# A sparse graph layer with norm: end matrices built after the stream, four tiles summed wholly at the end, wider norm groups, and x scaled on ScalarE

### Which function is being tuned?

```python
A = adj + jnp.eye(N)                       # adj: 4096 x 4096, zeros and ones, about 2 ones in a row
dinv = rsqrt(A.sum(axis=1))
A = A * dinv[:, None] * dinv[None, :]
h = concatenate([x[:2048] @ weightr, x[2048:] @ weightd])   # x: 4096 x 256
y = leaky_relu(A @ h + bias, 0.01)
out = layernorm(x + y)                     # over the 256 columns
```

### What was edited?

Tiles 24 to 27 leave the early sums: all three of their segments are summed in the end phase, as those of 28 to 31 were. The order of the pairs in the end phase is spelled out, with the four pairs that have three segments placed among the others. The matrices (`spread`) of the early sums are built as soon as a batch's lists are there and each has a place of its own, and all 48 matrices of the end phase are built before its first ending, in the two raw buffers that the stream has left. The norm's reciprocal roots are taken for groups of four pairs, with the last three groups smaller. ScalarE multiplies x by the root of the degree in place, 18 tiles in the stream and 14 after it, and VectorE adds a pair in one instruction. ScalarE makes all diagonals. TensorE's broadcast of the overflow mark moves behind the first four sums of the end phase, and GpSimd's last degrees move ahead of one gather.

```diff
--- before.py
+++ after.py
@@ -27,21 +27,21 @@
 LIST_LAG = 6
 TABLE_LAG = 3
 RING = 24
-S_RING = 20
 DIAGS = 12
 Y_BUFS = 8
 AFTER = 3
 Z_PAIRS = 8
 U_AHEAD = 2
-S_AHEAD = 12
-FULL_AT = 16
+FULL_FROM = 24
+X_EARLY = 9
+END_GROUPS = ((0, 1, 2, 12), (3, 4, 5, 13), (6, 7, 8, 14), (15, 9), (10,), (11,))
 
 
 def make_plan():
 
     lists_at = [BATCH * (R // BATCH) + LIST_LAG for R in range(TILES)]
     table_at = [(STARTS[s] + WIDTHS[s]) // P + TABLE_LAG - 1 for s in range(NS)]
-    todo = {R: [0, 1] for R in range(0, TILES, 2)}
+    todo = {R: [0, 1] for R in range(0, FULL_FROM, 2)}
     order, visits = [], []
     for t in range(TILES):
         now, seen = [], []
@@ -55,11 +55,13 @@
                 todo[R] = [s for s in left if s not in near]
         order.append(now)
         visits.append(seen)
-    full = [R + v for R, left in todo.items() if left for v in range(2)]
-    rest = [R for R in range(TILES) if R not in full]
-    ends = rest[:FULL_AT] + full + rest[FULL_AT:]
-    lasts = {R: (*todo[R // 2 * 2], NS - 1) for R in ends}
-    late = [(R, s) for R in ends for s in lasts[R]]
+    assert not any(todo.values()) and not order[TILES - 2] and not order[TILES - 1]
+    ends = [2 * m + v for ms in END_GROUPS for m in ms for v in range(2)]
+    lasts = {R: tuple(range(NS)) if R >= FULL_FROM else (NS - 1,) for R in ends}
+    ahead = [(R, s) for R in range(FULL_FROM, FULL_FROM + BATCH) for s in range(NS - 1)]
+    order[TILES - 2], order[TILES - 1] = ahead[:BATCH], ahead[BATCH:-1]
+    late = [(R, s) for R in ends for s in lasts[R] if (R, s) not in ahead]
+    late.insert(2, ahead[-1])
     return order, late, visits, ends, lasts
 
 
@@ -91,7 +93,12 @@
     stage_of = {(R, s): k for k, (R, segs) in enumerate(stage_segs) for s in segs}
     ringed = [g for now in GATHERS + [LATE] for g in now]
     place = {g: n for n, g in enumerate(ringed)}
-    built = [(R, s) for R, segs in stage_segs for s in segs]
+    LAST_ROWS = range(TILES - BATCH, TILES)
+    end_stages = [N_EARLY + n for n, R in enumerate(ENDS) if R not in LAST_ROWS]
+    last_stages = [N_EARLY + n for n, R in enumerate(ENDS) if R in LAST_ROWS]
+    built = sorted((R, s) for R, segs in stage_segs[:N_EARLY] for s in segs)
+    S_EARLY = len(built)
+    built += [(stage_segs[k][0], s) for k in [*end_stages, *last_stages] for s in stage_segs[k][1]]
     built_at = {g: n for n, g in enumerate(built)}
     firsts = [k for k, m in enumerate(earlier) if m < 0]
     first_no = {k: n for n, k in enumerate(firsts)}
...
     acc = sb("acc", [P, TILES, C])
     ring = sb("ring", [P, RING, C])
-    spread = sb("spread", [P, S_RING, P])
+    spread = sb("spread", [P, S_EARLY, P])
     junk = sb("junk", [P, ROW], bf16)
     x_all = sb("x_all", [P, TILES, C])
     x_cols = sb("x_cols", [P, 2, 2 * KC, P])
...
@@ -172,8 +179,17 @@
 
     N_CONSTS = 14
     PAIRS = TILES // 2
-    GROUPS_END = [(2 * q, 2 * q + 1) for q in range(TILES // 4 - 1)] + [(TILES // 2 - 2,), (TILES // 2 - 1,)]
+    GROUPS_END = []
+    for ms in END_GROUPS:
+        GROUPS_END.append(tuple(range(sum(map(len, GROUPS_END)), sum(map(len, GROUPS_END)) + len(ms))))
     group_of = {k: q for q, ks in enumerate(GROUPS_END) for k in ks}
+
+    def spread_of(n):
+
+        if n < S_EARLY:
+            return spread[:, n, :]
+        b, first = ((TILES - 3) % RAW, n - S_EARLY) if n - S_EARLY < TILES else ((TILES - 2) % RAW, n - S_EARLY - TILES)
+        return raw[:, b, first * P:(first + 1) * P]
 
     def y_pair(k):
 
@@ -285,6 +301,12 @@
                     act.wait_ge(y_ps, firsts[n - DIAGS] + 1)
                 nc.scalar.activation(diag[:, n % DIAGS, :], ident[:, :], ACT.Copy,
                                      scale=root[:, R:R + 1]).then_inc(diag_ok, 1)
+
+            def scale_x(m):
+                act.wait_ge(root_ok, m + 1)
+                for t in (2 * m, 2 * m + 1):
+                    nc.scalar.activation(x_all[:, t, :], x_all[:, t, :], ACT.Copy,
+                                         scale=root[:, t:t + 1]).then_inc(xs_ok, 1)
 
             turn_out(0)
             stage = 0
@@ -315,12 +337,19 @@
                     for k in range(stages_at[t], stages_at[t + 1]):
                         if k in first_no:
                             make_diag(k)
+                if t % 2 == 0 and 0 <= t // 2 - 3 < X_EARLY:
+                    scale_x(t // 2 - 3)
                 for R, _ in visits_of(t - 3):
                     act.wait_ge(y_ps, stage // 2 * 2 + 2)
                     act.wait_ge(row_st[R // 2], 32)
                     nc.scalar.copy(acc[:, R, :], y_ps_of(stage)).then_inc(acc_ok, 1)
                     stage += 1
 
+            for k in firsts[EARLY_DIAGS:]:
+                if stage_segs[k][0] not in LAST_ROWS:
+                    make_diag(k)
+            for m in range(X_EARLY, PAIRS - 1):
+                scale_x(m)
             act.wait_ge(find_ok, TILES)
 
             def sums_out(k):
@@ -344,6 +373,11 @@
             rooted = 0
             for k in range(PAIRS):
                 sums_out(k)
+                if k == 1:
+                    for n in firsts[EARLY_DIAGS:]:
+                        if stage_segs[n][0] in LAST_ROWS:
+                            make_diag(n)
+                    scale_x(PAIRS - 1)
                 if rooted < len(GROUPS_END) and GROUPS_END[rooted][-1] <= k - 1:
                     deviations(rooted)
                     rooted += 1
@@ -416,17 +450,14 @@
                     pe.wait_ge(g_ok, R + 1)
                 nc.tensor.matmul(y_ps_of(k), ident[:, :], acc[:, R, :], start=True, stop=False, skip_group_check=True)
                 if k in first_no:
-                    if k < N_EARLY:
-                        pe.wait_ge(diag_ok, first_no[k] + 1)
-                    else:
-                        pe.wait_ge(end_diag, first_no[k] - EARLY_DIAGS + 1)
+                    pe.wait_ge(diag_ok, first_no[k] + 1)
                     nc.tensor.matmul(y_ps_of(k), diag[:, first_no[k] % DIAGS, :], bias_rows[:, :],
                                      start=False, stop=False, skip_group_check=True)
                 pe.wait_ge(spread_ok, built_upto[k])
                 for s in segs:
                     rows, landed, value = rows_of(R, s)
                     pe.wait_ge(landed, value)
-                    i = nc.tensor.matmul(y_ps_of(k), spread[:, built_at[R, s] % S_RING, :], rows,
+                    i = nc.tensor.matmul(y_ps_of(k), spread_of(built_at[R, s]), rows,
                                          start=False, stop=s == segs[-1], skip_group_check=True)
                 i.then_inc(y_ps, 1)
 
@@ -448,11 +479,12 @@
                 for _ in visits_of(t - 2):
                     add_rows(stage)
                     stage += 1
-            pe.wait_ge(bad_ok, 1)
-            nc.tensor.matmul(list_bank[:, 0:1], ones[:, :], marks[:, 2:3], start=True, stop=True).then_inc(bad_ps, 1)
             while stage < len(stage_segs):
                 add_rows(stage)
                 stage += 1
+                if stage == N_EARLY + 4:
+                    pe.wait_ge(bad_ok, 1)
+                    nc.tensor.matmul(list_bank[:, 0:1], ones[:, :], marks[:, 2:3], start=True, stop=True).then_inc(bad_ps, 1)
 
         @block.gpsimd
         def _(pool):
@@ -528,11 +560,9 @@
                 nc.gpsimd.tensor_tensor(root[:, both], deg[:, both], dinv[:, both], ALU.mult).then_inc(root_ok, 1)
 
             for t in range(TILES):
-                if t == TILES - 1:
-                    gather(*GATHERS[t][0])
                 if t % 2 == 1:
                     degrees(t // 2)
-                for R, s in GATHERS[t][t == TILES - 1:]:
+                for R, s in GATHERS[t]:
                     gather(R, s)
                 if t % 2 == 1 and t < TILES - 1:
                     roots(t // 2)
@@ -604,19 +634,15 @@
 
             n_built = 0
 
-            def build(k):
+            def build(R):
                 nonlocal n_built
-                R, segs = stage_segs[k]
                 dve.wait_ge(lane_ok, R // BATCH + 1)
-                for s in segs:
-                    if n_built >= S_RING:
-                        dve.wait_ge(y_ps, stage_of[built[n_built - S_RING]] + 1)
-                    nc.vector.tensor_scalar(spread[:, n_built % S_RING, :], lanes32[:, :],
-                                            lane_row[:, R * NS + s:R * NS + s + 1], None,
+                while n_built < len(built) and built[n_built][0] == R:
+                    cell = R * NS + built[n_built][1]
+                    nc.vector.tensor_scalar(spread_of(n_built), lanes32[:, :], lane_row[:, cell:cell + 1], None,
                                             ALU.is_equal).then_inc(spread_ok, 1)
                     n_built += 1
 
-            stage = 0
             for t in range(TILES + 1):
                 j = t // BATCH - 1
                 for s in range(NS):
@@ -624,20 +650,22 @@
                         i = find(t, s)
                         if s == NS - 1:
```

(63 more changed lines are left out.)

### What does the profiler show before the change?

How to read it: one execution, slowest core, us unless ns; L and a number is a source line. 1 busy time by engine, 2 the same in 40 slices (tenths; PEclk the granted TensorE clock), 3 DMA queues, 4 the chain that set the end, 5 groups by cost and what they waited for, 6 DMA issues and landing times.

```text
span 292.2 us, 3101 instructions
## 1 busy us (share of the span) xinstructions
PE 172.5 (59%) x722; PEld 133.1 (46%) x722; DVE 246.3 (84%) x571; ACT 190.2 (65%) x251; POOL 120.9 (41%) x166
## 2 busy tenths in 40 slices
PE   1415426246063998609607995969697867677400
PEld 0314314234053887408505874858475544456300
DVE  0798499979979989996997999799966999997970
ACT  2556877768677878976986568789842444345450
POOL 6001101101153730610424785757878777776000
PEclk9987575675575899557966997979999999997955
DMA  6999999999999999999999999998533365656231
GB/s 227 399 420 419 412 417 420 408 421 418 399 424 409 405 404 415 415 391 425 419 365 411 408 404 401 410 397 341 153 90 107 94 174 167 179 172 176 88 108 41
DMA packets 32331, 93.18 MB, mean 319 GB/s; under 512 B 4019, under 2 KB 16950, under 8 KB 32310
## 3 DMA queue, kind: packets, MB, share of 16 engines
q1 hardware_dynamic: 23094, 76.16, 65.2%
q0 software_dynamic: 4608, 12.59, 14.1%
q10 hardware_dynamic: 4608, 4.20, 4.2%
HBM read 84.54 MB, written 8.39 MB: 318 GB/s over the span
## 4 chain that ended last, share of the span: by engine, by line
DMA 46%; issue 14%; DVE 13%; ACT 8%; POOL 7%; PE 6%; SPq 2%; ACTq 1%; POOLq 0%
DMA s_raw<-in_adj_dram 35%; DMA s_ring<-rows,s_lane_idx 11%; DVE s_found L565 7%; ACT s_junk L305 6%; POOL s_ring L504 6%; PE s_bank L429 3%; PE s_bank L381 3%; SPq L238 2%; DVE s_raw L674 1%; DVE s_raw L671 1%; ACTq L278 1%; ACT s_acc L272 1%; PE s_bank L417 1%; DVE s_stats L678 1%; ACT s_raw L335 1%
## 5 line engine op out<-in xcount | busy, mean ns | idle before, releaser
L565 DVE FIND_INDEX8 s_found<-s_ones,s_raw 128x8 uint32<-128x1416 f32 (+1 forms) x96 | 150.7, 1582 | 0.0
L305 ACT ACTIVATE s_junk<-s_raw 128x4120 bf16<-128x4120 f32 x31 | 112.8, 3638 | 39.9 <-DMA s_raw<-in_adj_dram 39.8
L504 POOL DMA_INDIRECT s_ring<-rows,s_lane_idx x96 | 95.1, 990 | 31.0 <-issue 22.2
L381 PE MATMUL s_bank<-s_weights,s_x_cols 128*128 128x256 f32 x128 | 50.5, 563 | 65.9 <-ACT s_x_cols L265 44.4
L381 PEld LDWEIGHTS s_bank<-s_weights,s_x_cols 128*128 128x128 f32 x128 | 35.1, 286 | 75.7 <-issue 63.9
L429 PE MATMUL s_bank<-s_ring,s_spread 128*128 128x256 f32 x192 | 61.4, 408 | 13.8 <-DMA s_ring<-rows,s_lane_idx 13.4
L417 PE MATMUL s_bank<-s_acc,s_ident 128*128 128x256 f32 x160 | 51.6, 406 | 6.0 <-ACT s_acc L321 6.0
L512 POOL TENSOR_SCALAR s_deg<-s_sums 128x2 f32<-128x2 f32 x15 | 4.3, 290 | 114.0 <-ACT s_junk L305 114.0
L429 PEld LDWEIGHTS s_bank<-s_ring,s_spread 128*128 128x128 f32 x192 | 35.3, 198 | 30.1 <-issue 14.6
L417 PEld LDWEIGHTS s_bank<-s_acc,s_ident 128*128 128x128 f32 x160 | 31.4, 203 | 10.6 <-ACT s_acc L321 6.5
L335 ACT ACTIVATE s_raw<-s_raw,s_stats 128x256 f32<-128x256 f32 x32 | 16.7, 589 | 13.4 <-DVE s_stats L697 13.4
(11 more groups left out here) (73 smaller groups left out, 137.6 us busy)
## 6 DMA issues: line engine op xcount, KB each, us to landing
s_raw<-in_adj_dram SPq DMA_DIRECT2D x64, 704.0 KB, 11.8
s_raw<-in_adj_dram SPq DMA_DIRECT2D x32, 640.0 KB, 9.6
s_x_all<-in_x_dram SPq DMA_DIRECT2D x8, 512.0 KB, 11.1
rows<-s_acc ACTq DMA_DIRECT2D x32, 128.0 KB, 7.1
out_dram<-s_raw SPq DMA_DIRECT2D x16, 256.0 KB, 2.3
s_ring<-rows,s_lane_idx POOLq DMA_INDIRECT x96, 4.7
s_weights<-in_L_gnn_weightr_dram SPq DMA_DIRECT2D x1, 256.0 KB, 8.4
s_weights<-in_L_gnn_weightd_dram SPq DMA_DIRECT2D x1, 256.0 KB, 14.3
```

The source lines that it names most:

```text
L305: nc.scalar.activation(junk[:, :], raw[:, t % RAW, :], ACT.Abs, accum_out=sums[:, t:t + 1]).then_inc(sum_ok, 1)
L381: i = nc.tensor.matmul(h_banks[m % 2][:, v * C:(v + 1) * C], x_cols[:, m % 2, v * KC + k, :], weights[:, side, k, :], start=(k == 0), stop ...
L504: nc.gpsimd.indirect_dma_start(rows, None, tables[s], bass.IndirectOffsetOnAxis(ap=lane_idx[:, R * NS + s:R * NS + s + 1], axis=0)).then_i ...
L565: return nc.vector.max_index(found[:, t // BATCH % 2, t % BATCH, s, :], ones[:, 0:K], seg_cols(t, s, K))
```

### What were the times without the change?

| | |
|---|---|
| time, median of 3 runs | 293.67 us (292.31 to 294.46) |
| profiled execution: time / span | 293.74 us / 292.2 us |
| busy: PE, DVE, ACT, POOL | 172.5, 246.3, 190.2, 120.9 us |
| DMA share and rate, 60 to 200 us | 1.02 to 1.03, 401 to 412 GB/s |
| DMA share, 210 to 230 us | 0.35 |
| DVE busy, 180 to 200 us | 17.71 of 20 us |
| DVE busy, 210 to 220 / 220 to 230 us | 7.14 / 7.23 of 10 us |
| DVE busy, 230 to 260 us | 28.34 of 30 us |
| mean granted clock of PE | 0.807 |

### Did it help?

The edit saved 1.2% of the run time.

The changed kernel took 289.63 us (289.31 to 290.32, four runs) beside 293.19 us for the kernel before: ratio 0.9877, 95% interval 0.9834 to 0.992, or 3.6 us less. Run again later, it took 289.78 us beside 293.87 us, ratio 0.9861 (0.9827 to 0.9894). The profiled execution took 289.39 us, with a span of 287.7 us against 292.2 us.

A forecast was written before the change was run, and what follows sets the result against it. DMA was taken to bound the stream, VectorE and GpSimd's gathers the end phase, VectorE being later. VectorE's net 5 us less work ends the endings at about 278 us against 282; 5 to 6 us off gives 288.2 us (284.0 to 292.5).

The forecast's parts named there:

- 5 to 6 us: Whole kernel: total saving forecast, since sixteen endings finish at about 278 us against 282 and the gathers allow about the same.
- The stream ends where it did: Adjacency-row stream until about 205 us: DMA engines are full and no more bytes move, so its end stays.
- the gathers gain 0 to 2 us: GpSimd's end phase: 96 gathers kept and only reordered, last degrees ahead of one gather, worth 0 to 2 us.
- The x additions save 3 to 4 us, the norm chains 3 us: VectorE's end phase: 16 additions cost 10 to 11 us instead of 14.1; nine norm chains of 0.98 us become six.
- Eight more matrices after the stream, 2.4 us more: VectorE after the stream: eight more matrices built at 0.3 us each, adding 2.4 us.
- The endings start near 230 us: VectorE's end phase: all 48 matrices precede the first ending, near 230 us, filling 5.6 us idle between 210 and 230.
- Sixteen endings of 3 us then end at about 278 us: VectorE's end phase: sixteen endings of 3 us each finish at about 278 us, against 282 before.
- The gathers allow about the same: GpSimd's end phase: with 4 us for landing, sum and eviction, the last pair is ready at about 273 to 275 us.
- The feared way to the other side: End phase: builds and scalings delay first endings, groups hold evictions, late heavy pairs overfill VectorE: 295 us; chance of slower 0.08.

### Why the forecast of 5 to 6 us less held in direction, and where its size came from

The kernel became 3.6 us faster (289.63 against 293.19 us, ratio 0.9877, interval 0.9834 to 0.992). The forecast was 288.2 us, 284.0 to 292.5.

**Main cause: VectorE's work came out of the endings.** An ending is what VectorE does for one pair of tiles, from the leaky ReLU to the norm's statistics. With that work put back alone (x scaled and added on VectorE, norm groups of two, matrices built between the endings) and everything else as changed, the kernel took 292.3 us, ratio 0.9962. VectorE then had one wait for a sum in the end phase, ahead of the first ending, and was busy 44.04 of the 47 us from 223 to 270 us; in the changed kernel it was 35.67 us, with 9.2 us of waits. The changed kernel, run again, took 289.8 us, ratio 0.9861, so 2.5 us (by the medians) to 3.0 us (by the ratios) of the gain hang on that work. How it acts is shown only in part. With the work back, VectorE reached the thirteenth of the sixteen pairs at 267.14 us, and that pair's sum was there at 266.72; in the changed kernel the sum was there at 264.91. VectorE's own time thus decided 0.4 us there, and 0.7 us in the endings behind it. The other 1.8 us stand in the later sum too: gathers issued from 255 to 269 us landed after 3.4 us instead of 2.9 (medians), while four finished pairs were stored in that stretch instead of one. No run moves the stores alone. The parts cannot be added: x and the groups put back alone gave 291.3 us, the builds alone 291.7 us, and in both VectorE still waited over 4 us for the last heavy pair (the two heavy pairs, tiles 28 to 31, have all three segments gathered only in the end phase). The remaining 1.1 us (ratio 0.9962 of 293.4 us) lies with what stayed: the order of the pairs, the tiles summed wholly at the end, the regrouped early matrices, the diagonals on ScalarE, the earlier degrees. Placing the heavy pairs ninth and tenth gave 291.1 us, which speaks for the order, but its profiled execution, the fastest of its ten runs, showed no later end, so this share is not settled.

**"The stream ends where it did" held, and so did "the gathers gain 0 to 2 us".** The DMA share falls from 1.0 to 0.9 at 201 us in both kernels. VectorE, which searches the adjacency for its ones, was 1.6 us sooner with the last rows (its last search began at 205.10 us, before at 206.71), and the first gather behind the last table rows began at 216.41 us instead of 217.91. One gather more stands behind it now, so the last gather of all begins at 268.17 us, before at 268.48: the gathers as a whole gained 0.3 us.

**"The x additions save 3 to 4 us, the norm chains 3 us" held in size.** The additions fell from 14.1 to 11.1 us, at 0.694 us for 512 columns; here an addition of two tensors took as long as the leaky ReLU over the same columns (0.695 us). The chains of norm steps fell from nine of about 0.98 us to six of 0.95 to 1.03 us, 2.9 us less.

**"Eight more matrices after the stream, 2.4 us more" was wrong.** From 205 us on VectorE builds 48 matrices in both kernels: the kernel before had 40 for the end phase and 8 for early sums that came after its last search.

**"The endings start near 230 us" was wrong.** They started at 223.08 us. A matrix was priced at the 0.3 us that its record lasts; back to back they follow each other every 0.205 us (36 in 7.39 us), so a record lasts longer than the distance to the next. Over 48 matrices that makes 4.6 of the 7 us; VectorE's last search, 1.6 us sooner, makes most of the rest.

**"Sixteen endings of 3 us then end at about 278 us" gave the right time by a wrong mechanism.** The statistics did end near 278 us, but not because VectorE was busy from 230 us. It began 7 us earlier than forecast and then waited 9.2 us for sums, 6.6 of them for the two pairs of tiles 28 to 31. That the time fits is luck: the early start and the waits nearly cancel. Nor did "5 to 6 us" follow from that time, as 282 less 278 is 4; in the profiled executions the last pair's norm steps ended at 281.97 us before and 277.74 after. VectorE's busy time from 205 us to the end fell further, from 67.6 to 59.8 us. Saved work and bound must be taken together: VectorE's saved time counts only until the next engine is the later one.

**"The gathers allow about the same" named the bound, but not its place.** The forecast put it at the last pair, ready at 273 to 275 us. The last pair was ready at 273.84 us, in that range, but VectorE came to it only at 274.56. The bound acted at the thirteenth pair, whose sum was complete at 264.3 us: four endings had still to be done from there, 15.0 us to the start of the last scaling, longer than the last three pairs' gathers (six, at 1.25 us each). With four gathers taken away ahead of that point (leaving out the first segment of tiles 28 to 31) the kernel took 286.3 us, 3.5 us less than the changed one, though VectorE's work shrank by only 0.8 us. The mis-sized term is this one: of the saving forecast, 5 to 6 us, 3.6 us came, and VectorE's idle time before the leaky ReLU rose from 3.5 to 9.4 us, nearly all of it waiting for sums of gathered rows.

**The feared way to the other side** (late first endings, ScalarE held back by groups of four, VectorE idle and then overfull behind the heavy pairs) came true in one item: VectorE was idle ahead of the heavy pairs and had four endings to do behind them. The first endings were not late (223.08 us, before 223.55).

### What carries over to other kernels?

When work leaves the busiest engine, look for the point at which the next engine's output becomes the later one, and count from there: the time won ends at that point, and the queue of work behind it stays. Where items of different weight pass through two engines in turn, the place of the heavy items can matter beside the sum of the work, since what follows the last heavy item is the tail (here the size of that was not settled). The distance between starts, not the mean duration of a record, is what a row of equal instructions costs.

### What did the runs show of the hardware?

A gather that GpSimd prepares in 0.95 us took longer at some times: with the matrices built between the endings, nine of 35 did, up to 1.50 us, and the last gather of the last heavy pair (tiles 30 and 31) came 1.8 us later than in the changed kernel. The five longest (1.36 to 1.50 us) each began within 0.2 us of a VectorE instruction over 512 columns with two inputs, with a second one right behind it. Other gathers that began as close to such instructions took 0.94 or 0.95 us (at 222.69 us in that run, at 233.18 and 253.09 us in the changed kernel), so the overlap alone does not decide it. The Trainium skill (GPSIMD Engine Reference, Specifications) says that GpSimd shares its access to SBUF with VectorE and contends with VectorE's instructions that have two inputs in SBUF; these five agree with it and those three do not, and no run took the overlap away, so this cause is argued and not shown.

TensorE's granted clock was 0.61 on average from 210 to 220 us, when it had next to nothing to do (busy 1.60 of 10 us), and 0.88 in the next 10 us. From 219.4 to 222 us it was 0.50, the lower of its two levels (1.2 GHz): the first two matmuls of the end phase, at 219.47 us, took 1.19 us together, where two later ones took 0.59 to 0.67.
